# An attention kernel whose causal mask for the row maximum moves from TensorE to the vector engine, with wider weight loads in the value products

## The diff under test

On diagonal steps the natural mask is no longer accumulated by TensorE: the vector engine adds it (from a 512-wide bf16 tile, zero but in its last 128 columns) in the instruction that takes the maximum, one call per head, which also writes the sum back to PSUM. Steps off the diagonal keep the reduction over two heads. The value products load 32 columns per head, the 17 of before and the 15 that lie behind them in the tile, and write 32 partitions; the tile gets 32 zeroed columns behind each sequence's values. GpSimd sets the new zeros.

```diff
-        causal, causal_t = sb("causal", [P, P], BF16), sb("causal_t", [P, P], BF16)
+        causal, causal_t = sb("causal", [P, BANK], BF16), sb("causal_t", [P, P], BF16)
...
-        v = sb("v", [P, B, NT, H, HD + 1])
+        v_all = sb("v_all", [P, B, VALUES + 2 * HD])
+        v = v_all[:, :, 0:VALUES].rearrange("p b (t h e) -> p b t h e", h=H, e=HD + 1)
...
-            nc.gpsimd.memset(v[:, 0:2, :, :, HD:HD + 1], 1.0).then_inc(v_set, 1)
+            for b in range(2):
+                nc.gpsimd.memset(v[:, b, :, :, HD:HD + 1], 1.0)
+                nc.gpsimd.memset(v_all[:, b, VALUES:], 0.0).then_inc(v_set, 1)
...
-            nc.gpsimd.tensor_copy(causal[:], d["causal_sb"][:, 0, :]).then_inc(masks_set, 1)
+            nc.gpsimd.memset(causal[:, 0:BANK - P], 0.0).then_inc(masks_set, 1)
+            nc.gpsimd.tensor_copy(causal[:, BANK - P:BANK], d["causal_sb"][:, 0, :]).then_inc(masks_set, 1)
...
-                nc.vector.tensor_reduce(top[:, n % 2, kc, :, a * NT + i], ps[:, dve_bank(job):dve_bank(job) + 2, 0:width(s)],
-                                        AX.X, ALU.max).then_inc(dve_done, 1)
+                if p == 0 and a == 0:
+                    dve.wait_ge(masks_set, 4)
+                w = width(s)
+                if DIAG[s]:
+                    for h in range(2):
+                        tile = ps[:, dve_bank(job) + h, 0:w]
+                        k = a * NT + i
+                        last = nc.vector.tensor_tensor_reduce(out=tile, in0=tile, in1=causal[:, BANK - w:BANK], scale=1.0,
+                                                              scalar=NEG, op0=ALU.add, op1=ALU.max,
+                                                              accum_out=top[:, n % 2, kc, h, k:k + 1])
+                else:
+                    last = nc.vector.tensor_reduce(top[:, n % 2, kc, :, a * NT + i],
+                                                   ps[:, dve_bank(job):dve_bank(job) + 2, 0:w], AX.X, ALU.max)
+                last.then_inc(dve_done, 1)
...
-                                            op_k[rows, slot, a, kc * BANK:kc * BANK + w], start=True, stop=not DIAG[s])
-                if DIAG[s]:
-                    for h in range(2):
-                        last = nc.tensor.matmul(ps[:, bank + h, w - P:w], ident_b[:], causal[:], start=False, stop=True)
+                                            op_k[rows, slot, a, kc * BANK:kc * BANK + w], start=True, stop=True)
...
-                    last = nc.tensor.matmul(ps[32 * h:32 * h + HD + 1, PV_BANK, o:o + w],
-                                            v[:, n // G, j, (n % G) * GH + h, :], probs[:, t % PB, h, 0:w],
+                    at = (j * H + (n % G) * GH + h) * (HD + 1)
+                    last = nc.tensor.matmul(ps[32 * h:32 * h + 2 * HD, PV_BANK, o:o + w],
+                                            v_all[:, n // G, at:at + 2 * HD], probs[:, t % PB, h, 0:w],
                                             start=(j == 0), stop=(o + P == BANK))
```

More of the change, by code:

```diff
@@ L75 @@
 SLOTS = 4
+VALUES = NT * H * (HD + 1)
 PARTS = 3
@@ L239, in stage_a @@
         h_ts = (out_t[:], probs[:, 0].rearrange("p (f c) n -> p f (c n)", f=2))
-        wmod = v[:, 2:4].rearrange("p b t h e -> p (b t h e)")[:, 0:2 * 6 * E].rearrange("p (k n) -> p k n", k=2)
+        wmod = v_all[:, 2:4].rearrange("p b n -> p (b n)")[:, 0:2 * 6 * E].rearrange("p (k n) -> p k n", k=2)
         mod_row = probs[0:B, 0].rearrange("p h n -> p (h n)")
@@ L399, in _ @@
             pool.wait_ge(dve_full, DVE_NO["modr", 2] + 1)
-            nc.gpsimd.memset(v[:, 2:4, :, :, HD:HD + 1], 1.0).then_inc(v_set, 1)
+            for b in range(2, 4):
+                nc.gpsimd.memset(v[:, b, :, :, HD:HD + 1], 1.0)
+                nc.gpsimd.memset(v_all[:, b, VALUES:], 0.0).then_inc(v_set, 1)
             for b in range(B):
@@ L828, in natural_scores @@
                 slot, w, bank = n % SLOTS, width(s), dve_bank(job)
-                if p == 0 and a == 0:
-                    pe.wait_ge(masks_set, 3)
                 if s == 0 and a == 0:
@@ L858, in scores_t @@
                         pe.wait_ge(ones_loaded, 32)
+                        pe.wait_ge(masks_set, 4)
                 act_slot_free(("st", t, 2 * a + 1))
@@ L881, in weigh_values @@
                         pe.wait_ge(pv_set, 1)
-                        pe.wait_ge(v_set, 2)
+                        pe.wait_ge(v_set, 4)
                     if s == 0 and n % G == 0:
```

## The program it belongs to

```python
scores = jnp.einsum('bhqd,bhkd->bhqk', q, k) * scale          # b=4, h=16, s=1024, d=16
causal = jnp.triu(jnp.ones((s, s), dtype=bool), k=1)
scores = jnp.where(causal[None, None], -jnp.inf, scores)
attn = jax.nn.softmax(scores, axis=-1)
out = jnp.einsum('bhqk,bhkd->bhqd', attn, v)
```

## Where the time went without the edit

| | before |
|---|---|
| time, median of 3 | 1296.54 us |
| profiled execution, its own time / span | 1303.12 / 1301.2 us |
| TensorE matmul busy | 1129.6 us (87%) |
| TensorE weight load busy | 650.7 us (50%) |
| vector engine busy | 732.6 us (56%) |
| ScalarE busy | 487.3 us (37%) |
| natural mask matmuls (L840) | 512, 75.8 us busy |
| row maximum (L641) | 384, 352.7 us busy |
| mean granted TensorE clock | 0.908 |

### Its profile

How to read it: one execution, slowest core, us unless ns; L and a number is a source line. 1 busy time by engine, 2 the same in 40 slices (tenths; PEclk the granted TensorE clock), 3 DMA queues, 4 the chain that set the end, 5 groups by cost and what they waited for, 6 DMA issues and landing times. The chain is left out here.

```text
span 1301.2 us, 18268 instructions
## 1 busy us (share of the span) xinstructions
PE 1129.6 (87%) x6796; PEld 650.7 (50%) x6796; DVE 732.6 (56%) x1156; ACT 487.3 (37%) x1013; POOL 347.4 (27%) x269
## 2 busy tenths in 40 slices
PE   5734978999999999999999998547998999999997
PEld 2312433344444444444444432325877877778786
DVE  5532666467666665667655650156656556565553
ACT  2122424566654665566555665100211211111110
POOL 1223531010001100110001000156554644544554
PEclk9776885799999999999999997758998999999999
DMA  6178522132224321242231000143213113031020
GB/s 224 65 161 163 187 86 83 24 67 45 51 66 99 51 51 25 44 98 51 50 67 51 2 2 1 36 134 116 80 35 113 61 52 113 0 113 70 28 98 17
DMA packets 54475, 93.63 MB, mean 72 GB/s; under 512 B 6820, under 2 KB 38180, under 8 KB 53380
## 3 DMA queue, kind: packets, MB, share of 16 engines
q1 hardware_dynamic: 51908, 90.90, 26.1%
q10 hardware_dynamic: 2496, 1.78, 0.4%
HBM read 66.70 MB, written 25.30 MB: 71 GB/s over the span
## 5 line engine op out<-in xcount | busy, mean ns | idle before, releaser
L641 DVE TENSOR_REDUCE top<-ps_attn 128x2 f32<-128x1024 f32 (+3 forms) x384 | 352.7, 955 | 162.7 <-PE ps_attn L840 120.5
L519 ACT ACTIVATE probs<-ps_attn 128x512 f32<-128x512 f32 (+3 forms) x768 | 337.0, 489 | 250.2 <-PE ps_attn L868 192.6
L1407 PE MATMUL ps_ffn<-h_parts,w_in 128*128 128x512 f32 x960 | 245.3, 406 | 6.1 <-DVE hidden L1299 6.0
L1407 PEld LDWEIGHTS ps_ffn<-h_parts,w_in 128*128 128x128 f32 x960 | 182.1, 196 | 46.9 <-DVE hidden L1299 7.4
L864 PE MATMUL ps_attn<-op_q,op_k 50*128 50x512 f32 (+3 forms) x768 | 173.7, 449 | 21.2 <-ACT probs L519 16.9
L836 PE MATMUL ps_attn<-op_k,op_q 48*128 48x512 f32 (+3 forms) x768 | 162.7, 440 | 13.6 <-DVE top L641 5.1
L887 PE MATMUL ps_attn<-probs,v 128*17 128x512 f32 (+3 forms) x1536 | 171.0, 518 | 0.0
L1191 ACT ACTIVATE act_g<-ps_ffn 128x512 f32<-128x512 f32 x80 | 47.9, 598 | 322.3 <-PE ps_ffn L1407 322.3
L426 POOL TENSOR_TENSOR x<-x,proj 128x512 f32<-128x512 f32 x16 | 20.4, 1273 | 473.1 <-DVE proj L688 473.1
L864 PEld LDWEIGHTS ps_attn<-op_q,op_k 50*128 50x128 f32 x768 | 74.6, 191 | 142.4 <-ACT probs L519 103.6
L1407 PE MATMUL ps_ffn<-w_out,hid_parts 128*128 128x256 f32 x960 | 137.8, 297 | 7.8 <-POOL hid_parts L1139 7.8
(11 more groups left out here) (132 smaller groups left out, 859.0 us busy)
## 6 DMA issues: line engine op xcount, KB each, us to landing
qk_parts<-parts SPq DMA_DIRECT2D x32, 512.0 KB, 2.8
share<-combine_d SPq DMA_DIRECT2D x8, 2048.0 KB, 7.2
op_k<-qk_parts SPq DMA_DIRECT2D x96, 128.0 KB, 4.4
op_q<-qk_parts SPq DMA_DIRECT2D x96, 128.0 KB, 4.6
x<-in_x SPq DMA_DIRECT2D x6, 1024.0 KB, 6.8
x<-x SPq DMA_DIRECT2D x8, 512.0 KB, 3.3
x_b<-x SPq DMA_DIRECT2D x8, 512.0 KB, 5.7
res<-x SPq DMA_DIRECT2D x8, 512.0 KB, 4.8
```

Of the source, the lines that this page charges most:

```text
L519: nc.scalar.activation(probs[:, t % PB, h, 0:w], ps[:, act_bank(job), 0:w], ACT.Exp, scale=float(HD) ** -0.5).then_inc(act_done, 1)
L641: nc.vector.tensor_reduce(top[:, n % 2, kc, :, a * NT + i], ps[:, dve_bank(job):dve_bank(job) + 2, 0:width(s)], AX.X, ALU.max).then_inc(dv ...
L1407: last = nc.tensor.matmul(dst, stationary(a), moving(c), start=start and k == 0, stop=stop and k == 2, skip_group_check=True)
```

## Timing with the edit

New time over old: 1.0135, so slower.

The changed kernel is slower. Ten runs beside ten of the kernel before had medians of 1314.73 us against 1299.64 us, a ratio of 1.0135 with a 95% interval of 1.008 to 1.019. A second comparison gave 1312.85 us against 1302.43 us, 1.0076 (1.0045 to 1.0106). The medians are over all executions, the ratios over those of each kernel's faster state alone, so the two differ a little.

The account below looks back on a forecast made before the run. The prediction took TensorE to bound the attention from about 230 to 800 us and summed 1296.5 - 51 (mask matmuls) + 6 (waits) = 1252 us, counting nothing for vector calls or wider loads; range 1236 to 1274 us.

Parts of the forecast that it names:

- Mask matmuls off TensorE: 51 us: Attention, 230 to 800 us: dropping 232 pairs of natural mask matmuls at 0.22 us each takes 51 us off TensorE.
- Vector calls off the path, 41 us of extra work: Diagonal steps: two fused calls cost 0.16 us more per pair, some 41 us over 256, absorbed by vector engine idle time.
- Loads of 32 columns at next to nothing: Value products: loading 32 columns in place of 17 should cost next to nothing; the load of 17 takes 96 ns.
- 6 us given back to ScalarE and vector waits: Steps of narrow natural tiles: TensorE needs about as long as four exponentials, 2.4 us; 6 us lost, vector waits included.
- The rival that was named: Attention: fused calls taking about 0.82 us make the vector engine the pacemaker, ending near 1310 us; slower by over 1%: 0.07.

## Afterwards

### Why the prediction was wrong

**The main cause.** The change does shorten TensorE's work, but it thins its stream in the attention, and the granted TensorE clock falls from 2.4 to 1.2 GHz for a part of most groups of heads, which gives back all of the gain; the wider weight loads then lose more of the clock. From 400 to 600 us the clock was 0.85 and 0.93 in two traces after, against 0.98 before. What shows that the clock is the cause and does not merely go along: five useless matmuls per group of heads, put where TensorE waited, brought it to 0.98 between 400 and 760 us (0.89 and 0.93 without them) and the kernel from 1312.85 to 1278.0 us, about 2% faster than before (0.9804, 0.975 to 0.9858). What in the stream decides on the clock stays open: that run waited longer for ScalarE than the changed kernel did, and with the mask matmuls put back as zeros, beside the fused calls, TensorE waited as little as before and still lost the clock in some groups (1364.12 us).

**Mask matmuls off TensorE: 51 us.** The size per pair, 0.22 us, was right: with no mask and the maximum taken over 64 columns only, a group at full clock takes 31.80 us against 35.35 before, 3.55 us, just 16 pairs. With the real vector work two comparable groups gained 2.57 and 1.98 us at full clock, since waits replaced part of the matmuls (in the second TensorE was busy 4.0 us less in a group 1.98 us shorter). The step that failed is the ground of the whole sum: the prediction read "busy for 195.35 of 200 us at a granted clock of 0.98" as two independent facts, subtracted the mask matmuls at that clock and had no term for a loss of clock. The clock did not stay when the stream got thinner. In one trace of the changed kernel 14 of the 16 groups of heads had some 108 us at 1.2 GHz (twice one minus the clock, times the length, over the groups) against 7 us in the same 14 groups before; at the 0.38 us for each that two groups of the run with the five idle matmuls differ by (35.78 us with 7.2 us at 1.2 GHz, 33.07 us with none) that is an estimate of 38 us lost against 14 x 2 to 2.6 = 28 to 36 us gained. The 14 groups measured 529.0 us against 526.7 before; with the idle matmuls they took 502.7.

**Vector calls off the path, 41 us of extra work.** The extra was smaller: two fused calls over 512 columns take 1.30 us, not 1384 ns, because the accumulator read of 141 ns runs under the next call, and the 41 us took the price of 512 columns for the narrower tiles too; in all the vector engine was busy for 762.4 us against 732.6. But "off the path" was wrong. With plain reductions and the natural mask left out the kernel took 1292.31 us, some 20 us less than with the fused calls, in runs from 1265.3 to 1300.14 us. It still dropped its clock, so the fused calls are not the only cause, but they have a part whose size the spread leaves open. The prediction counted on some 70 idle microseconds of the vector engine in 200. They are an average; in steps with wide natural tiles the fused calls follow each other without a gap, and ahead of the drop that was looked at TensorE stood still for 0.59 us behind them.

**Loads of 32 columns at next to nothing.** Right where the clock holds: added to the kernel before they gave 1.0035 (0.9995 to 1.0074), at 110 ns a load against 96. Wrong in the changed kernel: with 17 columns it takes 1297.15 us, with 32 columns 1312.85 us, side by side. So the whole of the measured slowdown hangs on the pair: the mask's move alone measured 0.9975 and 0.9937 of before, the loads alone 1.0035. Some 11 of the 15.7 us fall into the last stretch of the attention, where no natural scores are left and which took 80 us at a clock of 0.78 with 17 columns and 91 us at 0.61 with 32. Part of that was brought along: with 32 columns and the mask moved the stretch began at half clock, and kernels with 32 columns that began it at full clock took 84 to 87 us. Why wider loads go with a lower clock there, the runs do not tell; that stays open.

**6 us given back to ScalarE and vector waits.** The place was right: steps where ScalarE's exponentials are as long as TensorE's work. The size was not: from 230 to 760 us TensorE's waits for the two engines grew from 6.7 to 24.7 us in the trace after, 18 us more in place of 6, and on top of them came the lost clock, for which the sum has no term.

**The rival that was named,** a fused call at two cycles per element that makes the vector engine the pacemaker, did not happen; 0.65 us for 512 elements is about one and a quarter nanoseconds each with all overheads. That the kernel ended near the 1310 us which this rival had named is luck. The rival that did happen, less work at half the clock, was not among those weighed, though the trace of before already had two short drops in the middle of the attention (0.83 from 490 to 500 us, 0.87 from 570 to 580 us).

The Trainium skill, "TensorE: Matmul & The Clock Gate", section "What's actually happening", says that the throttled state is the default and that activity releases it. The run with five idle matmuls more in each group agrees: more matmuls, 0.98 against 0.89 and 0.93 between 400 and 760 us. The run with the masks put back as zeros does not: a group of 54.12 us stayed at 0.53 with TensorE busy for 54.02 us by the profile. The same page of the Trainium skill, section "Loop structure matters more than you think", has matmuls go cold when long DMA waits stand between them. These traces show the drop without such a wait: the longest single waits in front of the one that was looked at were 0.59 and 0.33 us, on a vector and a scalar result.

### What to carry to other kernels

A TensorE that is busy nearly all the time may owe part of its speed to being so. Before work is taken off it, look where the profile shows its waits and what the clock does behind them, and count the remaining work at both clocks; if the clock falls, try to fill the gaps (with useful work, or with idle matmuls that no one waits for) before giving up the change. Time two edits of one change apart and together: here each alone was near 1.00, and the pair was 1.0135 and 1.0076.

### What the runs showed of the hardware

In the changed kernel waits of a few tenths of a microsecond, the longest 0.59 us, were followed by 1.2 GHz for some 13 us of a group of 37 us. Such waits are not the whole of it: with idle matmuls in the gaps TensorE waited 16.5 us for ScalarE from 400 to 760 us, against 9.6 us without them, and the clock was 0.98. And the low clock can outlast the gaps: with the mask matmuls put back as zeros one whole group of 54.12 us ran at 0.53 although TensorE was busy for 54.02 us of it by the profile. A kernel's own spread goes along with the clock: a run of the changed kernel of 1301.82 us had a mean clock of 0.871, one of 1318.57 us 0.852.
